# An attention and mixture-of-experts layer on eight cores: routed weights gathered as f32 and split for every tile, dense low halves made on VectorE

## The diff under test

The 64 jobs are gone, and so are the DRAM tensors with split routed weights. The routed weights lie in DRAM as f32, in rows of 4096 elements, and each is gathered into an f32 buffer (`rsu` in the place of the dense f32 slots, `rsd` in the place of two of the dense buffers and of `vst`). For every routed tile, whether its expert is new or not, ScalarE writes four high pieces of 128x1024 and VectorE four low pieces for the up weights (`SU`), and as many for the down weights (`SD`). The low halves of the dense blocks are made by VectorE instead of GpSimd. The dense weights have six buffers instead of four until step 136, their f32 loads and splits stand one step earlier in the order, and the first routed tile comes 6 half steps later (the last one stays where it was). The preparation on the host changes the layout of the routed weights to match.

```diff
--- before.py
+++ after.py
@@ -13,13 +13,13 @@
 EPS = 1e-5
 TC = 2048
 NT = 16
-NW = 4
+NW = 6
 NF = 4
 NA_STEPS = 96
 NM = 256
 NI = 39
 NSLOT = NI * 128
-HR0 = 2
+HR0 = 8
 HTAIL = 58
 
 
@@ -59,6 +59,16 @@
     return NA_STEPS + (m - NA_STEPS) % 40
 
 
+def wslot_of(m):
+
+    return m % NW if m < NA_STEPS + 40 else (m - NA_STEPS - 40) % 4
+
+
+SLOT = [wslot_of(m) for m in range(NM)]
+
+PREV = [max([x for x in range(m) if SLOT[x] == SLOT[m]], default=-1) for m in range(NM)]
+
+
 def ln_sequence():
     seq = [("A", t) for t in range(4)]
     for c in range(4):
@@ -93,9 +103,7 @@
 
     for m in range(3, NM):
         if first_use(m):
-            put(max(2 * (m - 2), 0), ("W", m))
-    for n in range(64):
-        put(16 + (31 * n) // 8, ("J", n))
+            put(max(2 * (m - 2), 0) if m < 24 else 2 * (m - 3), ("W", m))
 
     for c in range(4):
         h0 = 48 * c + 16
...
@@ -150,7 +158,12 @@
     put(ho + 30, ("RM",))
     put(ho + 31, ("RT3",))
     put(ho + 33, ("G", 0), ("G", 1))
-    put(ho + 38, ("GU", 0), ("GD", 0))
+    put(ho + 46, ("GU", 0))
+    put(ho + 50, ("GD", 0))
+    put(ho + 52, ("SU", 0, 0), ("SU", 0, 1))
+    put(ho + 53, ("SU", 0, 2), ("SU", 0, 3), ("GU", 1))
+    put(ho + 57, ("SD", 0, 0), ("SD", 0, 1))
+    put(ho + 58, ("SD", 0, 2), ("SD", 0, 3), ("GD", 1))
 
     hr = 2 * NA_STEPS + 80
     for i in range(NI):
@@ -161,11 +174,17 @@
         if i + 2 < NI:
             put(b + 3, ("G", i + 2))
         if i + 1 < NI:
-            put(b + 3, ("GU", i + 1))
+            put(b + 3, ("SU", i + 1, 0), ("SU", i + 1, 1))
+            put(b + 4, ("SU", i + 1, 2), ("SU", i + 1, 3))
+        if i + 2 < NI:
+            put(b + 4, ("GU", i + 2))
         put(b + 4, ("D", i))
         put(b + 5, ("YE", i))
         if i + 1 < NI:
-            put(b + 5, ("GD", i + 1))
+            put(b + 5, ("SD", i + 1, 0), ("SD", i + 1, 1))
+            put(b + 6, ("SD", i + 1, 2), ("SD", i + 1, 3))
+        if i + 2 < NI:
+            put(b + 6, ("GD", i + 2))
     hc = hr + 240 - HTAIL + 4
     for k in range(16):
...
@@ -183,7 +202,7 @@
 
 ORDER = build_order()
 
-ITEMS = [x for x in ORDER if x[0] in ("W", "J")]
+ITEMS = [x for x in ORDER if x[0] == "W"]
 PLACE = {x: q for q, x in enumerate(ITEMS)}
 
...
@@ -216,8 +235,8 @@
     x_att = din("x_att", [TC, 1024])
     x_res = din("x_res", [TC, 1024])
     wblk = din("wblk", [64, 128, 1024])
-    wru = din("wru", [8, 4, 128, 1024])
-    wrd = din("wrd", [8, 4, 128, 1024])
+    wru = din("wru", [1024, 4096])
+    wrd = din("wrd", [1024, 4096])
     cpk = din("cpk", [128, 192])
     cfl = din("cfl", [128, 232])
     maskw = din("maskw", [8, 16384])
@@ -228,8 +247,6 @@
         return nc.dram_tensor(name, list(shape), dt, kind="Internal").ap()
 
     sblk = scr("sblk", [64, 128, 2048])
-    sru = scr("sru", [1024, 8192])
-    srd = scr("srd", [1024, 8192])
     xs = scr("xs", [TC, 2048])
     sxT = scr("sxT", [NT, 128, 2048])
...
@@ -273,9 +290,17 @@
         widx = at("widx", region(160), 40, I32)
         ids = at("ids", region(160), 40, I32)
 
-        wsf = at("wsf", region(NF * 4096), NF * 1024, F32)
-        wb = at("wb", region(NW * 4096), NW * 2048, BF16)
-        spl = at("spl", region(8192), 4096, BF16)
+        rf = region(NF * 4096)
+        wsf = at("wsf", rf, NF * 1024, F32)
+        rsu = at("rsu", rf, 4096, F32)
+        rw = region(NW * 4096)
+        wb = at("wb", rw, NW * 2048, BF16)
+
+        r5 = region(8192)
+        assert r5 == rw + 24576
+        vst = at("vst", r5, 4096, BF16)
+        rt = at("rt", r5, 2048, F32)
+        rsd = at("rsd", rw + 16384, 4096, F32)
 
         r1 = region(32768)
...
@@ -371,6 +391,8 @@
         t_d = sem("pe_routed_down")
         a_init = sem("act_gate_hi")
         a_hi = sem("act_w_hi")
+        a_su = sem("act_routed_up_hi")
+        a_sd = sem("act_routed_down_hi")
         a_ln = sem("act_ln")
         a_rs = sem("act_rstd")
         a_xh = sem("act_x_hi")
@@ -387,6 +409,8 @@
         a_y = sem("act_y")
         v_c = sem("dve_chain")
         v_init = sem("dve_gate_lo")
+        v_su = sem("dve_routed_up_lo")
+        v_sd = sem("dve_routed_down_lo")
         v_var = sem("dve_var")
         v_xn = sem("dve_xn")
...
@@ -440,39 +464,20 @@
         def qk_head(w, l, head):
             return qk_v[0:64, w, l, :, head, :]
 
-        def item_src(x):
-            if x[0] == "W":
-                return wblk[step_block(x[1])]
-            e, q = x[1] // 8, x[1] % 8
-            return wru[e, q] if q < 4 else wrd[e, q - 4]
-
-        def item_tile(x):
-
-            return (wb, 2048 * (x[1] % NW)) if x[0] == "W" else (spl, 2048 * (x[1] % 2))
-
-        def job_dst(n):
-            e, q = n // 8, n % 8
-            t = sru if q < 4 else srd
-            return t[128 * e:128 * e + 128, :].rearrange("p (l q f) -> p l q f", l=2, q=4)[:, :, q % 4, :]
-
         def wslot(q):
             return wsf[:, 1024 * (q % NF):1024 * (q % NF) + 1024]
 
         def block_stored(E, m):
 
-            E.wait_ge(s_ws[m % NW], 16 * w_stores(m))
+            E.wait_ge(s_ws[SLOT[m]], 16 * w_stores(m))
 
         def w_stores(m):
 
-            return sum(1 for x in range(m + 1) if x % NW == m % NW and first_use(x))
+            return sum(1 for x in range(m + 1) if SLOT[x] == SLOT[m] and first_use(x))
 
         def w_loads(m):
 
-            return sum(1 for x in range(m + 1) if x % NW == m % NW and not first_use(x))
-
-        def stored(E, n):
-
-            E.wait_ge(s_st[n % 2], 16 * (n // 2 + 1))
+            return sum(1 for x in range(m + 1) if SLOT[x] == SLOT[m] and not first_use(x))
 
         def wait7(E, use):
...
@@ -509,19 +514,20 @@
             E.dma_start(out=qk.bitcast(F32)[64:72, :], in_=maskw).then_inc(s_mask, 16)
             for tok in ORDER:
                 kind = tok[0]
-                if kind in ("W", "J"):
+                if kind == "W":
                     q = PLACE[tok]
                     if q + NF - 1 < len(ITEMS):
                         f32_load(q + NF - 1)
                 elif kind == "M":
-                    m = tok[1] + NW - 1
-                    if tok[2] == 0 and m < NM and not first_use(m):
-                        E.wait_ge(t_w, m - NW + 1)
+
+                    m = PREV.index(tok[1] - 1) if tok[2] == 0 and tok[1] and tok[1] - 1 in PREV else NM
+                    if m < NM and not first_use(m):
+                        E.wait_ge(t_w, PREV[m] + 1)
                         block_stored(E, first_step(m))
-                        if first_use(m - NW):
-                            block_stored(E, m - NW)
-                        E.dma_start(out=wb[:, 2048 * (m % NW):2048 * (m % NW) + 2048],
-                                    in_=sblk[step_block(m)]).then_inc(s_w[m % NW], 16)
+                        if first_use(PREV[m]):
+                            block_stored(E, PREV[m])
+                        E.dma_start(out=wb[:, 2048 * SLOT[m]:2048 * SLOT[m] + 2048],
+                                    in_=sblk[step_block(m)]).then_inc(s_w[SLOT[m]], 16)
                 elif kind == "LNc":
                     if tok[1] + 2 < 32:
...
@@ -631,19 +637,11 @@
             rows_max = E.to_reg(1023)
             for tok in ORDER:
                 kind = tok[0]
-                if kind in ("W", "J"):
-                    q = PLACE[tok]
-                    tile, o = item_tile(tok)
-                    E.wait_ge(a_hi, q + 1)
-                    E.tensor_tensor(tile[:, o + 1024:o + 2048], wslot(q), tile[:, o:o + 1024],
-                                    ALU.subtract).then_inc(g_lo, 1)
-                    E.wait_ge(g_lo, q + 1)
-                    if kind == "W":
-                        E.dma_start(out=sblk[step_block(tok[1])], in_=tile[:, o:o + 2048]).then_inc(
-                            s_ws[tok[1] % NW], 16)
-                    else:
-                        E.dma_start(out=job_dst(tok[1]), in_=tile[:, o:o + 2048].rearrange(
-                            "p (l f) -> p l f", l=2)).then_inc(s_st[tok[1] % 2], 16)
+                if kind == "W":
+                    m, q = tok[1], PLACE[tok]
+                    o = 2048 * SLOT[m]
+                    E.wait_ge(v_wl, q + 1)
+                    E.dma_start(out=sblk[step_block(m)], in_=wb[:, o:o + 2048]).then_inc(s_ws[SLOT[m]], 16)
                 elif kind == "XBB":
                     t = tok[1]
                     E.wait_ge(s_xb[t % 4], 16 * (t // 4 + 1))
...
@@ -665,18 +663,21 @@
                 elif kind in ("GU", "GD"):
                     i = tok[1]
                     E.wait_ge(v_id, 1)
-                    if i == 0:
-                        E.wait_ge(t_s, 64)
-                        stored(E, 62)
-                        stored(E, 63)
                     if kind == "GU":
                         if i:
-                            E.wait_ge(t_u, i)
-                        dst, src, s = rwu, sru, s_gu
+                            E.wait_ge(v_su, 4 * i)
+                        else:
```

(84 more changed lines are left out.)

## The program it belongs to

```python
xn = layernorm(x)                                   # x: [2, 8192, 1024], f32
# attention among the 16 heads of one token, head dimension 64
q, k, v = split(xn @ w_qkv.T)                       # [b, n, 16, 64] each
attn = softmax(einsum('bnhd,bngd->bnhg', q, k) * 64 ** -0.5)
o = swapaxes(einsum('bnhg,bngd->bnhd', attn, v), 1, 2).reshape(b, n, 1024)
att = o @ w_proj.T + b_proj
# feed-forward: a router picks 2 of 8 experts for each token, beside a shared expert
h = einsum('th,eih->tei', xn, up_weights)           # up: [8, 512, 1024]
r2 = relu(h) ** 2
routed = einsum('tei,ehi,te->th', r2, down_weights, cw)   # down: [8, 1024, 512], cw: 2 non-zero weights a token
shared = relu(xn @ shared_up_weight.T) ** 2 @ shared_down_weight.T
out = x + att + (routed + shared)
```

## Where the time went without the edit

| | |
|---|---|
| median of 3 runs | 2194.14 us (2190.72 to 2207.55) |
| profiled execution | 2190.08 us, span 2188.4 us on its slowest core |
| busy, share of the span | TensorE 91%, VectorE 39%, ScalarE 27%, GpSimd 26% |
| mean granted TensorE clock | 0.97 |
| moved by the DMA engines | 434.81 MB, mean 199 GB/s |

### Its profile

One profiled execution on the slowest core, in us unless ns is written; L12 is line 12 of the kernel. 1 busy time (PEld: TensorE's weight loads), 2 busy tenths in 40 slices (PEclk: granted clock), 3 DMA queues, 4 the chain that ended last, 5 costly groups with the idle time before them and its releaser, 6 DMA issues.

```text
span 2188.4 us, 38667 instructions; the slowest of 8 cores (2167.8 to 2188.4 us)
## 1 busy us (share of the span) xinstructions
PE 1984.8 (91%) x14426; PEld 1085.5 (50%) x14426; DVE 845.6 (39%) x1414; ACT 594.8 (27%) x1279; POOL 570.7 (26%) x425
## 2 busy tenths in 40 slices
PE   3968889888888898879899999999999999999997
PEld 1433444454454444424355565565565665665443
DVE  3234775676576448746023211112321111123332
ACT  2334434444444345512122211111221111122100
POOL 2545113112211245567512111111211111112220
PEclk9989999999999999989999999999999999999999
DMA  7699659847954986779863535354634453442797
GB/s 186 200 250 297 192 163 245 252 137 193 289 201 151 249 259 201 204 253 302 264 235 107 175 107 201 119 180 126 241 97 164 133 206 135 149 160 95 266 302 260
DMA packets 158136, 434.81 MB, mean 199 GB/s; under 512 B 56440, under 2 KB 56696, under 8 KB 155896
## 3 DMA queue, kind: packets, MB, share of 16 engines
q1 hardware_dynamic: 118064, 294.39, 44.0%
q0 software_dynamic: 39888, 137.94, 19.3%
HBM read 426.46 MB, written 135.79 MB: 257 GB/s over the span
## 4 chain that ended last, share of the span: by engine, by line
PE 62%; DMA 10%; DVE 9%; issue 6%; ACT 5%; SPq 4%; POOL 3%; DVEq 0%; ACTq 0%; POOLq 0%
PE p L701 20%; PE p L702 19%; PE p L703 19%; SPq L552 3%; ACT e_sb L1326 3%; DMA xs<-xrow 3%; PE p L799 2%; DVE phl L1033 2%; POOL wb L638 2%; DMA wb<-sblk 2%; DMA wsf<-wrd 2%; DMA wsf<-wblk 1%; DVE ats L1009 1%; DVE phl L1030 1%; DMA xa<-x_att 1%
## 5 line engine op out<-in xcount | busy, mean ns | idle before, releaser
L638 POOL TENSOR_TENSOR spl<-wsf,spl 128x1024 bf16<-128x1024 f32 x64 | 149.5, 2337 | 454.3 <-ACT spl L1253 453.9
L701 PE MATMUL p<-wb,hT 128*128 128x512 bf16 x512 | 198.0, 387 | 30.9 <-POOL wb L638 26.3
L701 PE MATMUL p<-xgT,rwu 128*128 128x128 bf16 x1248 | 211.0, 219 | 1.2 <-DVE xgT L1040 1.2
L703 PE MATMUL p<-xgT,rwu 128*128 128x128 bf16 x1248 | 211.0, 219 | 0.0
L702 PE MATMUL p<-xgT,rwu 128*128 128x128 bf16 x1248 | 211.0, 219 | 0.0
L701 PE MATMUL p<-xaT,wb 128*128 128x512 bf16 x512 | 200.9, 392 | 10.2 <-DVE vst L973 5.1
L702 PE MATMUL p<-xaT,wb 128*128 128x512 bf16 x512 | 200.0, 391 | 0.0
L703 PE MATMUL p<-xaT,wb 128*128 128x512 bf16 x512 | 199.4, 389 | 0.0
L702 PE MATMUL p<-wb,hT 128*128 128x512 bf16 x512 | 197.7, 386 | 0.0
L703 PE MATMUL p<-wb,hT 128*128 128x512 bf16 x512 | 197.5, 386 | 0.0
L701 PE MATMUL p<-xrT,wb 128*128 128x512 bf16 x512 | 197.1, 385 | 0.0
(11 more groups left out here) (184 smaller groups left out, 3807.6 us busy)
## 6 DMA issues: line engine op xcount, KB each, us to landing
wb<-sblk SPq DMA_DIRECT2D x192, 512.0 KB
wsf<-wblk SPq DMA_DIRECT2D x64, 512.0 KB, 8.6
sblk<-wb POOLq DMA_DIRECT2D x64, 512.0 KB, 8.0
ysc<-yst SPq DMA_DIRECT2D x39, 512.0 KB
wsf<-wru SPq DMA_DIRECT2D x32, 512.0 KB, 7.9
sru<-spl POOLq DMA_DIRECT2D x32, 512.0 KB, 8.6
wsf<-wrd SPq DMA_DIRECT2D x32, 512.0 KB, 7.8
srd<-spl POOLq DMA_DIRECT2D x32, 512.0 KB, 8.7
```

Source lines behind the costliest of these rows:

```text
L638: E.tensor_tensor(tile[:, o + 1024:o + 2048], wslot(q), tile[:, o:o + 1024], ALU.subtract).then_inc(g_lo, 1)
L701: E.matmul(dst, a_h, b_h, start=first, stop=False)
L703: return E.matmul(dst, a_l, b_h, start=False, stop=stop)
```

## Timing with the edit

The edit saved 3.9% of the run time.

| | before | after |
|---|---|---|
| median | 2193.9 us (2190.72 to 2207.55, 4 runs) | 2111.85 us (2109.05 to 2114.06, 4 runs) |
| ratio to before | | 0.9614, 95% interval 0.9572 to 0.9656 |
| span, median of the 8 cores | 2176.5 us | 2102.9 us |
| busy TensorE / VectorE / ScalarE / GpSimd | 91 / 39 / 27 / 26% | 93 / 57 / 39 / 11% |
| mean granted clock, one core to another | 0.967 to 0.974 | 0.985 to 0.990 |

What follows compares the result with a forecast made beforehand. The prediction took TensorE to bound the kernel nearly everywhere. From 2194 us it took 50 us gained (20, 22 and 8) and added 10 lost (8 and 2), giving 2154 us, range 2125 to 2190.

Steps and rivals of the forecast that it cites:

- 50 us gained and 10 lost: Whole kernel: gains of 20, 22 and 8 us; losses of 8 us at routed tiles and 2 us from VectorE's low halves.
- From the rest of attention 8 us: Later attention: ScalarE loses its waits for job data, 8 us gained.
- the two stretches with first-time splits: Early and at the feed-forward start: TensorE idle 30.3 us of 110, and 19.9 + 11.5 us, while weights are first split.
- First attention chunk 20 us: Early stretch: TensorE's weights stand behind a 16.5 us routed job load; 20 of 30.3 idle us come back.
- 2 us for this: Dense weights: 64 low halves moved to VectorE, some beside the attention ticks, cost 2 us.
- First feed-forward chunk 22 us: Feed-forward start: GpSimd's queue sits 20.2 us on the bias load, low half behind it; 22 of 31.4 us come back.
- Routed splits lose 8 us: Routed tiles: added split pieces fit beside TensorE, but evacuations sometimes stand behind a pair of pieces, 8 us lost.
- 65% was forecast: Routed stretch: 8 to 10 us more per tile make VectorE about 65% busy, which fits beside TensorE.
- a rival at 2 us a tile: Routed tiles: late up-weight splits hold TensorE, 39 tiles cost 78 us, kernel 2222 us; chance of slower 0.10.

## Review

### Why the prediction had the direction right and the size wrong

The forecast was 2154 us, with a range of 2125 to 2190; the kernel takes 2111.85. The forecast had 50 us gained and 10 lost. Measured by stretches of the profiled execution (median of the cores), 103 us were gained (18.3 in the first attention chunk, 42.9 in the other three, 41.5 in the first feed-forward chunk) and 29 lost (27.4 in the stretch with the routed tiles, 1.7 in the last one).

**The main cause: the 64 routed jobs are gone.** Each loaded 512 KB of f32 weights, had ScalarE and GpSimd split them, and stored 512 KB. The kernel before without the jobs, all else kept, took 2097.55 us, 0.9573 of before: 92 us of span. Cutting the jobs step by step says what in them cost time, in the median span of the cores: 2176.5 before; 2154.1 with GpSimd's part cut to 8 columns; 2150.8 with ScalarE's part cut too; 2098.8 with the loads and stores cut as well; 2084.4 without the jobs. So GpSimd's passes cost 22 us, ScalarE's copies about 3, which is not clear of noise, the transfers 52, and what was left of the jobs (their place in the in-order queues and buffers, and the short steps; not separated) 14. The timed ratios of the four kernels in the same order, 0.9879, 0.9898, 0.9636 and 0.9573, give 27, -4, 57 and 14 us.

**"From the rest of attention 8 us": wrong, it was 42.9.** This is the step that failed. The forecast took its gain from the two stretches with first-time splits, where TensorE was plainly idle, and for the later attention chunks counted only ScalarE's waits for job data. There were none: on core 1 its 37 copies for jobs in these chunks had 0.0 us of idle before them, and cutting the copies themselves gave 3.7 us. Two costs of the jobs were missed. First, their traffic: in these chunks the DMA share was 0.73, and the store of a layernormed row tile took 10.5 us to land. ScalarE needs it gone before it writes that buffer again, and TensorE waits for what it writes. With both splits of the jobs cut the store still took 9.9 us, and TensorE's waits for what ScalarE then writes were 18.9 us; with the transfers cut as well the store landed in 6.4 us, these waits were 1.8 us, and the stretch was 18.6 us shorter. Second, GpSimd held VectorE: cutting its passes alone took 16.0 us off, as ten pieces of the softmax row had been held for 17.3 us together. Both show as something else in the rows: as a mean of 426 ns for 256 pieces whose median is 344, and as "ScalarE waited for a store".

**"First attention chunk 20 us": 18.3, for a reason partly misread.** The forecast had TensorE's weights behind a job's load of 16.5 us. Between 110 and 220 us TensorE has no wait for weights; of its 30.3 idle us, 28.2 are five waits at the transposes of x, for two operations of ScalarE:

```profile
PE p L799 <- ACT xrt L1352: 16.1, 3, 8.0
PE p L799 <- ACT xrow L1270: 12.1, 2, 11.1
```

The first is the evacuation of the transposes before. It stood in ScalarE's queue behind a job's high half, which waited for its load. The second is the high half of the next rows, and its long wait was not for a job's load but for a store of earlier rows to land, as in the later chunks. ScalarE's timeline:

```profile
153.02 1.04 ACT L1270 CAST xrow<-xa 128x1024 bf16<-128x1024 f32 x1 [12.18 <-DMA xs<-xrow]
...
192.24 1.04 ACT L1253 CAST spl<-wsf 128x1024 bf16<-128x1024 f32 x1 [6.71 <-DMA wsf<-wrd]
```

Without the jobs the stretch falls by 26.6 us. With the low halves of the dense blocks on VectorE, 7.5 us of that are lost again: with them back on GpSimd the stretch took 185.0 us, not 192.5. The forecast had 2 us for this. So 18.3 near 20 is in part luck: two larger numbers, neither of them forecast.

**"First feed-forward chunk 22 us": 41.5.** The forecast had the low halves held for 20.2 us behind the bias load in GpSimd's queue. That is how long the load took; GpSimd stood idle for 5.2 us of it, and made two low halves meanwhile. TensorE waited 26.3 us in this chunk for low halves from GpSimd, and two waits of these, 5.0 and 6.2 us, were for low halves just behind the bias additions. So the wait named is there, but it is small. Two causes added up in its place. Without the jobs, with GpSimd still making the low halves, the chunk falls by 25.9 us, and TensorE's waits for low halves are 6.9 us. In the kernel after, with the low halves put back on GpSimd, it takes 275.5 us instead of 257.1, so moving them to VectorE is worth 18.4. What the trace shows of their cost on GpSimd is again that they hold VectorE: TensorE's waits for the low halves themselves were 2.4 us there (6.0 in the kernel after), but one wait of 12.8 us was for an evacuation that stood in VectorE's queue behind the router's pieces, and these took 58.3 us instead of 29.8. In the kernel before, 13 low halves of `hT` took 2.01 to 2.37 us instead of 0.69, 20.9 us more in all. That this hold makes all of the 18.4 us is not shown. The six buffers and the earlier splits gave nothing there that shows: without jobs and with the low halves on GpSimd the chunk took 275.5 us with them and 272.7 us without.

**"Routed splits lose 8 us": 27.** The load on the engines was estimated fairly well: VectorE is busy 581 of 1052 us there, 55% (65% was forecast), and a piece takes 1.25 us. A second step that failed is the size of what that does to TensorE. With the splits of all but the first tile cut to 8 columns the routed stretch takes 1017.4 us against 1052.0, so they cost 35 us, 0.9 us a tile; that is 7 us under the kernel before, for a reason that stays open. Most of the cost is not load but order: two of the pieces stand in VectorE's queue ahead of the copy of `xgT` (transposed x of the tile) that the next product waits for, in all 39 tiles, and TensorE waited for the copy 24 times, 23.8 us in all. The forecast named a rival at 2 us a tile: splits that wait for TensorE's last use of the up weights, in queues that also evacuate the banks. The second half of it came true, with the pieces of the down weights, at less than half the price; TensorE has no wait for the up weights in the stretch. And the gain that it was set against was twice as large.

**Granted clock.** In the later attention chunks the granted clock, a mean over stretches at 2.4 and at 1.2 GHz, was 0.95 before and 0.98 after, and TensorE's busy time for nearly the same number of matmuls fell from 505.3 to 495.0 us. The forecast noted the low clock of two stretches and gave it no term; here 10 us of the 43 came as busy time at a higher clock. TensorE's idle time fell there too, from 69.7 to 38.0 us; that the fewer gaps raised the clock was not tested alone.

### What to carry to other kernels

Work that is "off the critical path" on an idle engine still has three prices: the DMA time of its bytes, the place it takes in in-order queues, and, for GpSimd passes, what they hold up on VectorE (52, at most 14, and 22 us here). Price background work over every stretch in which it runs, not only where TensorE stands idle because of it; a group whose mean lies well above its median (426 against 344 ns here) and a store that lands in 10 us instead of 6 are where it shows. When work moves to an engine with time to spare, look at what it will stand in front of in that queue: here 55% load was harmless, and two pieces of 1.25 us ahead of a copy were not.

### What the runs showed of the hardware

A pass of GpSimd and some VectorE instructions exclude each other for their whole length. In the kernel before, a VectorE piece that reads two operands from SBUF and starts 0.1 to 0.5 us into a GpSimd pass of 2.11 us ends just after that pass: 12 pieces of `phl` took 1.76 to 2.18 us instead of 0.345. It works the other way too: where GpSimd's pass began some 0.33 us ahead of an `xrow` piece of 1.21 us, that piece kept its time and GpSimd's pass took 3.52 us instead of 2.11, in 13 cases. Pieces that read PSUM were left alone: 25 of `qk` that began during a GpSimd pass had a median of 683 ns, against 688 for all. With GpSimd's part of the jobs at 8 columns the longest `phl` piece took 354 ns. By the Trainium skill's page "SBUF — State Buffer", section "SBUF: two separate sides", VectorE and GpSimd share one pair of ports under an exclusive lock held for the whole instruction, by a VectorE operation in a two-port mode or with two SBUF inputs (the latter only against a GpSimd operation that reads SBUF, as these passes do). The trace agrees, with 2.175 us against 0.345 for one of 128x128. The page also has it that whichever starts first gets the pair; by the recorded starts that is not so in the 13 cases of `xrow`, where GpSimd's start stands 0.33 us ahead and VectorE kept its time.

A transfer of 512 KB from SBUF took a median of 10.5 us to land where the DMA share was 0.73, and 6.4 us where it was 0.50 (with the jobs' transfers cut), both in the later attention chunks, 13 transfers each.
